# Pairs of graphs in a two-layer graph network: the first hypergraph product by seven block products

## The diff under test

Iterations now take two graphs, A and B. Their `gx` matrices, each 128 nodes by 512, are stacked and seen as 2 x 2 blocks (graph by half of the 512 features), and W1T as 2 x 2 blocks of 256 x 512. The four block results (graph by half of h) come from seven block products in place of eight: P1 = gxA1 B11, P2 = gxA2 B21, P3 = S4 B22, P4 = gxB2 T4N, P5 = S1 T1, P6 = S2 T2, P7 = S3 T3, with S1 = gxB1 + gxB2, S2 = S1 - gxA1, S3 = gxA1 - gxB1, S4 = gxA2 - S2. T1 to T4N are sums of W1's blocks made once at the start. Then u2 = P1 + P6, u4 = u2 + P5, u3 = u2 + P7 and

- h of A: P1 + P2 (first half), u4 + P3 (second half)
- h of B: u3 + P4 (first half), u4 + P7 (second half)

A block product is 2 blocks x 3 passes = 6 passes of 512 columns: 42 a pair in place of 48. The sums are made partly on VectorE, partly on GpSimd; ScalarE scales partial sums into `h`, GpSimd adds the bias, VectorE adds the last product from PSUM. The base of the last residual moves from VectorE to GpSimd, in four operations a graph in place of two. Small per-graph operations of VectorE are done for both graphs at once. `v` (beta times W2) comes from eight f32 products on TensorE in place of ScalarE products, GpSimd sums and one f32 product. W1 is split in seven blocks of 256 x 512, and its scale comes from sums of absolute values. Buffers: `z` is written over `h`, `y_out` over `r1`; `u_ps` and `y_ps` share a bank; h has three banks in place of two. The pipeline ends 7 graphs after the last in place of 4, and every engine's order is new.

```diff
@@ gpsimd, in every iteration (before: nothing) @@
+            def sum_1(i):
+                pool.wait_ge(gxB_done, i + 2)
+                ...
+                nc.gpsimd.tensor_tensor(S[:, S1, :], gxB[:, 0:HALF], gxB[:, HALF:D], ALU.add).then_inc(S1_done, 2)
+            def bias_e1(i):
+                pool.wait_ge(e1_scaled, i + 2)
+                ...
+                nc.gpsimd.tensor_tensor(h[:, 0, 0:D], h[:, 0, 0:D], b1_all[:, 0:D], ALU.add).then_inc(e1_biased, 2)
+            def sum_u4(i):
+                pool.wait_ge(e5_done, i + 2)
+                pool.wait_ge(u2_done, i + 2)
+                nc.gpsimd.tensor_tensor(u4, u4, u2, ALU.add).then_inc(u4_done, 2)
+            def half_base(n, s, b, p):
+                pool.wait_ge(x1_done, n + 1)
+                ...
+                nc.gpsimd.tensor_tensor(base_y[:, b, :], x1[:, s, :], b2_all[:, :], ALU.add).then_inc(half_done, 1)
+                nc.gpsimd.tensor_scalar_mul(beta_y, v_all[:, :], dn[:, p, 2:3]).then_inc(beta_done, 1)
+            def bias_base(n, b):
+                ...
+                nc.gpsimd.tensor_tensor(base_y[:, b, :], base_y[:, b, :], beta_y, ALU.add).then_inc(bias_done, 1)
+            def base(n, s, b):
+                pool.wait_ge(bias_done, n + 1)
+                nc.gpsimd.tensor_tensor(base_y[:, b, :], base_y[:, b, :], x1[:, s, :], ALU.add).then_inc(base_done, 1)
+            def iteration(i, e):
+                    bias_u3(i - 4)
+                    bias_u4B(i - 4)
+                    sum_1(i - 2)
+                    half_base(i - 2, 0, 2 * ((e + 1) % 2), 2 * ((e + 3) % 4))
+                    bias_base(i - 2, 2 * ((e + 1) % 2))
+                    base(i - 2, 0, 2 * ((e + 1) % 2))
+                    bias_e1(i - 2)
+                    half_base(i - 1, 1, 2 * ((e + 1) % 2) + 1, 2 * ((e + 3) % 4) + 1)
+                    sum_u4(i - 2)
+                    bias_base(i - 1, 2 * ((e + 1) % 2) + 1)
+                    bias_u4A(i - 2)
+                    base(i - 1, 1, 2 * ((e + 1) % 2) + 1)
+                    gxB2_low(i - 2)
@@ tensor @@
-                hi_passes(h_ps[n], gxT_hi, [w1_hi[:, k, cols] for k in range(KD)],
-                          [w1_lo[:, k, cols] for k in range(KD)], True)
...
-                lo_passes(h_ps[n], gxT_lo, [w1_hi[:, k, cols] for k in range(KD)], True).then_inc(h_ready[n], 1)
+            def block_product(ps, hi, lo, b):
+                for k in range(2):
+                    c = slice(k * P, (k + 1) * P)
+                    nc.tensor.matmul(ps[:, :], hi[:, c], w1_hi[:, b, k, :], start=(k == 0), stop=False)
+                    nc.tensor.matmul(ps[:, :], hi[:, c], w1_lo[:, b, k, :], start=False, stop=False)
+                for k in range(2):
+                    c = slice(k * P, (k + 1) * P)
+                    done = nc.tensor.matmul(ps[:, :], lo[:, c], w1_hi[:, b, k, :], start=False, stop=(k == 1))
+                return done
+            def product_6(i):
+                pe.wait_ge(e1_done, i + 2)
+                pe.wait_ge(e1_scaled, i + 2)
+                pe.wait_ge(S_hi_done, i + 2)
+                pe.wait_ge(S_lo_done, i + 2)
+                block_product(hx_ps, S_hi[:, S2, :], S_lo[:, S2, :], T2).then_inc(p6_ready, 2)
...
+            def make_v():
+                pe.wait_ge(beta_spread, KH)
+                for k in range(KH):
+                    pe.wait_ge(w2_loaded[k * PIECES // KH], 16)
+                    done = nc.tensor.matmul(hy_ps[:, :], beta_rows[:, k, :], stage_a[:, k, :], start=(k == 0),
+                                            stop=(k == KH - 1))
@@ tensor, the new order (its conditions left out) @@
+                xw_high_passes(i); aggregate_u_low(i - 6, ...); l0_high_passes(i); transpose_adj(i)
+                xw_low_passes(i); product_4(i - 4); l0_low_passes(i); w2_high_passes(i - 5, 1, 0)
+                aggregate_B_high(i - 2, ...); make_G(i + 1, 1); w2_high_passes(i - 5, 1, 1)
+                aggregate_B_low(i - 2, ...); neighbours_high(i); w2_low_passes(i - 5, 1)
+                aggregate_A_high(i - 2, ...); neighbours_low(i); transpose_adj(i + 1)
+                aggregate_A_low(i - 2, ...); xw_high_passes(i + 1); l0_high_passes(i + 1)
+                xw_low_passes(i + 1); aggregate_u_high(i - 5, ...); product_1(i - 2)
+                l0_low_passes(i + 1); aggregate_u_low(i - 5, ...); product_2(i - 2)
+                product_5(i - 2); product_6(i - 2); w2_high_passes(i - 4, 0, 0)
+                neighbours_high(i + 1); w2_high_passes(i - 4, 0, 1); neighbours_low(i + 1)
+                make_G(i + 2, 0); w2_low_passes(i - 4, 0); product_3(i - 2); product_7(i - 2)
+                aggregate_u_high(i - 4, ...)
@@ scalar @@
+                nc.scalar.activation(gxB[:, :], gx_ps[:, :], ACT.Identity, scale=GX_SCALE).then_inc(gxB_done, 2)
+                nc.scalar.activation(S_hi[:, :, :], S[:, :, :], ACT.Identity).then_inc(S_hi_done, 2)
+                nc.scalar.activation(e1, hx_ps[:, :], ACT.Identity).then_inc(e1_done, 2)
+                nc.scalar.activation(h[:, 0, 0:D], hx_ps[:, :], ACT.Identity, scale=dn[:, p, 0:1]).then_inc(e1_scaled, 2)
...
@@ vector @@
-                nc.vector.scalar_tensor_tensor(out=h[:, c], in0=h_ps[n][:, :], scalar=dn[:, p, 0:1], in1=b1_all[:, c],
-                                               op0=ALU.mult, op1=ALU.add).then_inc(h_biased[n], 1)
+                nc.vector.scalar_tensor_tensor(out=S[:, S2, :], in0=gx_ps[:, 0:HALF], scalar=-GX_SCALE, in1=S[:, S1, :],
+                                               op0=ALU.mult, op1=ALU.add).then_inc(S2_done, 2)
+                nc.vector.tensor_tensor(S_lo[:, :, :], S[:, :, :], S_hi[:, :, :], ALU.subtract).then_inc(S_lo_done, 2)
+                nc.vector.scalar_tensor_tensor(out=h[:, 0, 0:D], in0=hy_ps[:, :], scalar=dn[:, p, 0:1], in1=h[:, 0, 0:D],
+                                               op0=ALU.mult, op1=ALU.add).then_inc(hAa_done, 2)
+                nc.vector.tensor_tensor(u2, hx_ps[:, :], e1, ALU.add).then_inc(u2_done, 2)
+                nc.vector.tensor_tensor(u2, hz_ps[:, :], u2, ALU.add).then_inc(u3_done, 2)
...
```

More of the change, by code:

```diff
@@ L20, with later, within, is_first @@
 TINY = 1.1754944e-38
-WEIGHT_TOP = 256.0
-AGG_SCALE = 8.0
-U_SCALE = 2.0 ** -12
+WEIGHT_TOPS = (2.0 ** 12, 2.0 ** 14)
+AGG_SCALE = 2.0
+GX_SCALE = AGG_SCALE / PART_SCALE ** 2
+U_SCALE = 2.0 ** -18
 MAX_FLOOR = 2.0 ** -100
[L27 to L54, removed]
+B11, B21, B22, T1, T2, T3, T4N = range(7)
+S1, S2, S3, S4 = range(4)
+def later(n, count):
+    return not isinstance(n, int) or n >= count
+def within(n, graphs):
+    return not isinstance(n, int) or 0 <= n < graphs
+def is_first(n):
+    return isinstance(n, int) and n == 0
+def x_loads(n, p):
+    return (n - p) * 4 + 16
+def adj_loads(i, q):
+    return (i - 2 * q) * 8 + 32
+def stores(n, s):
+    return (n - s) * 8 + 16
+def transposes(n, s):
+    return (n - s) * 16 + 32
 def two_layer_graph_kernel(nc, x_pair, adj_pair, W0T, W1T, b1, gamma_beta, W2T, b2, out):
@@ L127, in two_layer_graph_kernel @@
         x1 = sb("x1", [P, 2, D])
[L128 to L133, removed]
+        x1_hi = sb("x1_hi", [P, 2, D], F16)
+        x1_lo = sb("x1_lo", [P, 2, D], F16)
+        gxA_hi = sb("gxA_hi", [P, D], F16)
+        gxA_lo = sb("gxA_lo", [P, D], F16)
+        gxB = sb("gxB", [P, D])
+        gxB2_hi = sb("gxB2_hi", [P, HALF], F16)
+        gxB2_lo = sb("gxB2_lo", [P, HALF], F16)
+        S = sb("S", [P, 4, HALF])
+        S_hi = sb("S_hi", [P, 4, HALF], F16)
+        S_lo = sb("S_lo", [P, 4, HALF], F16)
+        h = sb("h", [P, 2, DH])
         z_hi = sb("z_hi", [P, DH], F16)
         z_lo = sb("z_lo", [P, DH], F16)
-        zT_hi = sb("zT_hi", [P, 2, KH, P], F16)
-        zT_lo = sb("zT_lo", [P, 2, KH, P], F16)
+        zT = sb("zT", [P, 2, 2, KH, P], F16)
         u_hi = sb("u_hi", [P, D], F16)
         u_lo = sb("u_lo", [P, D], F16)
[L140 to L143, removed]
+        T_diff = sb("T_diff", [P, 2, D])
+        e1 = T_diff[:, 0, :]
+        u4 = T_diff[:, 1, :]
+        u2 = beta_rows[:, 0:BANK // P, :].rearrange("p k n -> p (k n)")
+        stage_a = sb("stage_a", [P, K0, D])
+        base_y = stage_a[:, 0:4, :]
+        r1 = stage_a[:, 4:6, :]
+        beta_y = stage_a[:, 6, :]
         st0 = sb("st0", [P, 6])
@@ L338, in _ @@
+            for i in range(-4, 8, 2):
+                iteration(i, i // 2 % 4)
+            with pool.Fori(8, GRAPHS - 8, 8) as i:
+                for e in range(4):
+                    iteration(i + 2 * e if e else i, e)
+            for i in range(GRAPHS - 8, GRAPHS + 8, 2):
+                iteration(i, i // 2 % 4)
         @block.tensor
@@ new lines, in w0_high, with xw_high_passes @@
+            def w0_high(n, ps, first, parts_made):
+                for a in range(2):
+                    ks = range(first + a * KD // 2, first + (a + 1) * KD // 2)
+                    if not later(n, 1):
+                        pe.wait_ge(w_lo_done, parts_made - 1 + a)
```

(186 more changed lines are left out.)

1395 lines of the change are left out of this document (809 added, 586 removed).

## The computation

```python
H = (adj != 0)                                  # [n, 128, 128]
def hypergraph_conv(x, adj, W, b):
    xw = einsum('ncd,hd->nch', x, W)
    m = Be[:, :, None] * einsum('nce,nch->neh', H, xw)
    return Dn[:, :, None] * einsum('nce,neh->nch', H, m) + b

# layer 0: W is 512 x 1024
agg = einsum('bij,bjf->bif', adj, x) / maximum(sum(adj, -1), 1e-6)
x = layernorm(x + relu(einsum('bnf,of->bno', concatenate([x, agg], 2), W)))
# layer 1: W1 is 1024 x 512, W2 is 512 x 1024
h = layer_norm(relu(hypergraph_conv(x, adj, W1, b1)), gamma, beta)
x = layernorm(x + hypergraph_conv(h, adj, W2, b2) + x)
```

## The kernel as it stood

| | |
|---|---|
| time, median of 3 (range) | 2412.13 us (2411.05 to 2412.55) |
| profiled execution: time, span | 2411.67 us, 2409.8 us |
| PE (TensorE matmul) busy | 2369.6 us, 98% |
| PEld (TensorE weight load) busy | 1378.7 us, 57% |
| DVE (VectorE) busy | 1844.8 us, 77% |
| ACT (ScalarE) busy | 1048.6 us, 44% |
| POOL (GpSimd) busy | 12.1 us, 1% |
| mean granted TensorE clock | 0.994 of full speed |
| chain of waits that ended last | PE 96%, DVE 2%, ACT 1% |

### One profiled run, no edit

The page is one execution under the profiler, slowest core; times in us unless marked ns, Lnnn a source line. Parts: engine busy times, 40 slices in busy tenths (PEclk is TensorE's granted clock), DMA queues, the critical chain, the costliest instruction groups (busy, mean ns, idle before and its releaser), DMA issues.

```text
span 2409.8 us, 39582 instructions
## 1 busy us (share of the span) xinstructions
PE 2369.6 (98%) x11910; PEld 1378.7 (57%) x11910; DVE 1844.8 (77%) x5547; ACT 1048.6 (44%) x1946; POOL 12.1 (1%) x20
## 2 busy tenths in 40 slices
PE   6999999999999999999999999999999999999997
PEld 4555555555555555555555555555555555555553
DVE  6777777777777777777777777777777777777775
ACT  3444444444444444444444444444444444444443
POOL 2000000000000000000000000000000000000000
PEclk8999999999999999999999999999999999999999
DMA  5223323232322333232323323232332333232222
GB/s 186 64 75 82 82 72 82 75 83 72 85 76 78 79 78 83 72 85 74 80 76 81 82 72 83 74 83 72 85 80 75 80 76 83 72 85 77 77 55 55
DMA packets 328659, 191.92 MB, mean 80 GB/s; under 512 B 276720, under 2 KB 293120, under 8 KB 328640
## 3 DMA queue, kind: packets, MB, share of 16 engines
q1 hardware_dynamic: 328384, 190.90, 30.3%
q0 software_dynamic: 256, 0.79, 0.1%
HBM read 90.97 MB, written 33.55 MB: 52 GB/s over the span
## 4 chain that ended last, share of the span: by engine, by line
PE 96%; DVE 2%; ACT 1%; DMA 0%; issue 0%; SPq 0%; DVEq 0%; ACTq 0%
PE u_ps L481 9%; PE u_ps L482 9%; PE h_ps L343 9%; PE u_ps L487 9%; PE h_ps L349 9%; PE h_ps L344 9%; PE l_ps L349 5%; PE xw_ps L344 5%; PE xw_ps L343 5%; PE l_ps L343 5%; PE l_ps L344 5%; PE xw_ps L349 5%; PE l_ps L421 2%; PE gx_ps L358 1%; PE y_ps L504 1%; PE l_ps L427 1%
## 5 line engine op out<-in xcount | busy, mean ns | idle before, releaser
L481 PE MATMUL u_ps<-w_hi,zT_hi 128*128 128x512 f16 x1024 | 391.6, 382 | 4.4 <-DMA zT_lo<-z_lo 4.4
L343 PE MATMUL h_ps<-w_hi,gxT_hi 128*128 128x512 f16 x1024 | 391.2, 382 | 4.3 <-DVE w_lo L958 4.3
L482 PE MATMUL u_ps<-w_lo,zT_hi 128*128 128x512 f16 x1024 | 390.1, 381 | 0.0
L344 PE MATMUL h_ps<-w_lo,gxT_hi 128*128 128x512 f16 x1024 | 389.8, 381 | 0.0
L608 ACT ACTIVATE G_hi<-adj_ps 128x128 f16<-128x128 f32 x128 | 35.4, 277 | 648.3 <-PE y_ps L504 648.3
L888 DVE SCALAR_TENSOR_TENSOR h<-h_ps,dn,b_all 128x512 f32<-128x512 f32 x256 | 191.4, 748 | 79.7 <-PE h_ps L349 78.6
L349 PE MATMUL h_ps<-w_hi,gxT_lo 128*128 128x512 f16 x1024 | 241.9, 379 | 0.0
L487 PE MATMUL u_ps<-w_hi,zT_lo 128*128 128x512 f16 x1024 | 241.9, 379 | 0.0
L343 PE MATMUL xw_ps<-w_hi,xT_hi 128*128 128x512 f32 x512 | 226.5, 442 | 8.9 <-DVE w_lo L956 8.9
L343 PE MATMUL l_ps<-w_hi,xT_hi 128*128 128x512 f32 x512 | 226.3, 442 | 0.0
L768 DVE COPY dsum<-adj_ps 128x2 f32<-128x2 f32 x128 | 20.4, 159 | 252.4 <-ACT G_hi L608 252.4
(11 more groups left out here) (128 smaller groups left out, 4534.8 us busy)
## 6 DMA issues: line engine op xcount, KB each, us to landing
x_in<-in_x_pair SPq DMA_DIRECT2D x128, 512.0 KB, 3.5
out<-y_out SPq DMA_DIRECT2D x128, 256.0 KB, 2.3
adj_in<-in_adj_pair SPq DMA_DIRECT2D x128, 128.0 KB, 2.0
stage_a<-in_W0T SPq DMA_DIRECT2D x4, 512.0 KB, 6.8
stage_b<-in_W1T SPq DMA_DIRECT2D x4, 512.0 KB, 9.9
stage_a<-in_W2T SPq DMA_DIRECT2D x4, 512.0 KB, 5.3
zT_hi<-z_hi SPq DMA_TRANSPOSE x128, 3.3
zT_lo<-z_lo SPq DMA_TRANSPOSE x128, 3.2
```

What stands on the lines that cost most here:

```text
L343: nc.tensor.matmul(ps[:, :], hi[:, k * P:(k + 1) * P], w_hi[k], start=(first and k == 0), stop=False)
L344: nc.tensor.matmul(ps[:, :], hi[:, k * P:(k + 1) * P], w_lo[k], start=False, stop=False)
L481: nc.tensor.matmul(u_ps[:, :], zT_hi[:, p, k, :], w2_hi[:, k, :], start=(k == 0), stop=False)
L482: nc.tensor.matmul(u_ps[:, :], zT_hi[:, p, k, :], w2_lo[:, k, :], start=False, stop=False)
```

## A guess before measuring

The prediction took TensorE to bound the kernel: 2412 us - 83 for passes saved + 3 of waits + 17 at start and end = 2349 us, 8 in 10 between 2334 and 2378.

## On the chip

Faster: a run takes 1.3% less time than it did.

The changed kernel takes 2379.99 us (median of 4 runs, 2376.61 to 2381.48), the kernel before 2411.72 us (4 runs): ratio 0.9867, interval 0.9855 to 0.9878. It is 1.3% faster: 32 us where 63 were forecast, and 2 us above the upper end of the range (2334 to 2378).

The account below looks back on a forecast made before the run.

Parts of the forecast that it names:

- TensorE is the bound, before and after: Mid-run TensorE is busy 184.00 of 184.00 us and never waits; it was expected to keep the bound after the change.
- Six passes a pair are worth 1.30 us, 83 us in all: TensorE's W1 passes: 6 of 48 a pair go, 0.216 us each; 1.30 us a pair, 83 us over 64 pairs.
- VectorE stays at about 28 us a pair, so TensorE waits some 3 us in all: VectorE loses about 7.2 us a pair, gains about 7.5, from 28.4; below 35.46 us, leaving TensorE some 3 us of waits.
- a bank to be freed: Where the forecast placed TensorE's some 3 us of waits: a product waiting until a bank is freed.
- GpSimd at 19 us a pair has room; the danger is that it takes twice as long beside VectorE and sets the pace at 38 us: GpSimd's thirteen 512-column operations and two halves: 19 us a pair; rival: 38 us a pair, 2506 us; chance of slower 0.10.
- Start and end cost 17 us more, 6 of them for v: Start and end grow 17 us: W1 splitting, eight f32 products for v (some 6 us), last pair's handover and z buffer.

## Review

### Why the direction was right and the size wrong

The main cause of the outcome: TensorE sets the pace and six passes of 0.216 us a pair are gone, 83 us in all; 28 us of it are lost in the pairs (the forecast had 3) and 22 us at start and end (it had 17), so about 32 us are left. Of the 28 us, 16 are a wait for VectorE, which GpSimd's instructions hold up: with GpSimd's work cut to one column the wait was gone.

- *TensorE is the bound, before and after.* Right. It is busy 183.61 of 184 us in the middle of the changed kernel, and with six more passes left out the kernel took 2327.7 us, 52 less. (In that run VectorE ended waits as well.)
- *Six passes a pair are worth 1.30 us, 83 us in all.* Right as the length of the passes, which are 0.216 us apart as before; but a pair went from 36.75 to 35.90 us only. With one product of six passes made twice, three of every four pairs took 36.93 us, 1.29 us above the 35.65 us of a pair without waits: where nothing waits, a pass is worth its full length.
- *VectorE stays at about 28 us a pair, so TensorE waits some 3 us in all.* This is the step that failed: waits and slower passes cost 28 us in the pairs and not 3. VectorE's list was added up rightly (27.4 us a pair with GpSimd's work cut to one column), but by durations taken while GpSimd stood still. With GpSimd at work VectorE is busy 32.3 us a pair: 342 us of its time are above undisturbed durations, a `dcol` of two columns takes 967 ns on average for 163. It hands over `u_lo`, the low part of u, late, and TensorE waits for it, not for a bank to be freed, as the prediction had it. With GpSimd's steady work cut to one column the kernel took 2357.1 us, 22.9 less; VectorE fell to 1798 us, a pair to 35.65, and the wait vanished. With nothing but TensorE's two u_hi passes moved behind the next eight, 2369.3 us. So 15.8 of the 28 us lost in the pairs are GpSimd's holds. The other 12 us are in the new order itself, which the prediction put at nothing: 0.10 us a pair in slightly wider f32 passes (0.2331 for 0.2308 us, and 0.2328 to 0.2332 in the variants, apart from stretches at half clock, GpSimd busy or not; cause open) and about 0.09 us in changes between kinds of pass.
- *GpSimd at 19 us a pair has room; the danger is that it takes twice as long beside VectorE and sets the pace at 38 us.* It took 108.06 of 184 us, 21.1 a pair, and never set the pace. The interference was foreseen, but in the wrong direction: it is mostly VectorE that is held. One line shows the other one: the sum for `u4` takes 2435 ns on GpSimd, beside a `z_lo` of VectorE, where its neighbours of that size take 1.28 to 1.65 us; `z_lo` itself keeps its 1.22 us. The Trainium skill, page "SBUF — State Buffer", section "Who interferes with whom", states this as a rule: the two engines share a pair of ports under a lock held for a whole instruction, which VectorE needs for an operation with two SBUF inputs (beside a GpSimd instruction that reads SBUF, as all fifteen of a pair do) or in a mode that uses two ports, and the second to come waits. By that rule, the trace agrees: `xT_lo`, `x_lo` and SBUF-only scalar operations are stretched (1017 ns for 658, 1011 for 692), `u_lo` from PSUM (667 ns), statistics and reciprocals are not. Which mode an instruction ran in, the trace doesn't show.
- *Start and end cost 17 us more, 6 of them for v.* The sum was about right (21.9 by the spans), its parts weren't. With v made from one product the kernel took 2377.7 us, 2.3 less, not 6. With GpSimd's work cut to one column start and end took 7 us less, so GpSimd, by its holds or its own durations, is about a third of it; in the changed kernel TensorE idled 10.4 us more in the first 140 us and 5.8 more in the last 100. The rest wasn't taken apart.
- *The base of the last residual is better off on GpSimd.* Putting it back on VectorE, at places not tuned, cost 44 us (2424.3): a wait of 1.0 us a pair for `u_lo`. At these places the holds are the smaller price; better places weren't tried.

What stays open: why f32 passes are 1% wider, and what of the time could be had by placing VectorE's instructions with two SBUF inputs where GpSimd rests.

### What to carry to other kernels

When work moves to GpSimd, price VectorE anew: each of its instructions with two SBUF inputs, or a scalar operation from SBUF, however small, can last as long as the GpSimd instruction beside it (here some 5 us a pair). Look at what VectorE hands over last before a TensorE wait and give the pass that waits a later place: two lines moved were worth 10.7 us. Even where the bounding engine has no idle time, a saving of passes needn't be worth its full length: here two savings of 83 us gave 55 us (in the pairs) and 52 us. Look at the pairs one by one before naming the cause: with the second of these savings an average of 35.09 us hid three pairs of about 34.6 us and one of 36.5, in which the loop body (four pairs) began anew.

### What the runs showed of the hardware

- A held VectorE instruction carries its hold in its duration and not as idle time: the waits name nothing, only the spread of durations of one form (160 to 1241 ns for `dcol`) shows it.
- A long loop body is loaded anew each time round. Before, no engine idled at the loop's start, and the two instruction queues, q8 and q14, carried nothing between 159 and 2307 us. In the changed kernel VectorE does, 13 times and 31.9 us in all:

```profile
DVE adj_norm L1104 <- issue: 31.9, 13, 2.6
```

  With GpSimd at one column and the same list it costs TensorE nothing visible: TensorE was busy 184.00 of 184 us, and the four pairs of a trip took the same time. Where VectorE has little room it does cost: with the two u_hi passes moved, TensorE was 0.39 us late once in every trip (one run through the loop body, four pairs), and with six passes a pair fewer the pair with the loop's start took 1.8 us more than the others. With six passes a pair more TensorE's own list is loaded anew too, which cost it 41 us of idle time and stretches at half clock. How long a list may be was not measured. The queues of instructions tell of it: in the changed kernel q14 brings seven packets of 8 KB in every trip, four of them around its start; in all q14 went from 10 packets to 118 with VectorE's longer list, q8 from 18 to 136 with TensorE's. That these two queues belong to these two engines is inferred from that.
